# Gram stage: high and low part of an own tile interleaved per slot in SBUF, stored by halves of the slots

### What does this kernel compute?

```python
def layer(x, w_proj, fft_filter):
    y = einsum('oc,bchw->bohw', w_proj, group_norm(x, 32))     # 1x1 convolution
    yp = 8 x 8 patches of y
    f = rfft2(yp) * fft_filter                                 # per channel and frequency
    return x + irfft2(f)
x = layer(x, w0, f0)
x = layer(x, w1, f1)
```

### What was edited?

The two parts of an own tile lie slot by slot beside each other in SBUF, as they do in DRAM. Before, each part was one block of [64 slots, 192 channels] per partition, stored by one transfer with runs of 192 fp16 values (384 bytes); now a transfer carries both parts of 32 slots, one run of 24,576 bytes per partition. The bytes are the same. The two semaphores `low_stored` and `high_stored` become one, `tile_stored`, and every wait on it is for both transfers of a tile. The odd tiles' high part stays where it was.

```diff
-        high_low = sb("high_low", [P, 2, SLOTS, CH], F16)
-        low = high_low[:, 1]
+        high_low = sb("high_low", [P, SLOTS, 2, CH], F16)
+        low = high_low[:, :, 1, :]
...
         def high_of(n):
 
-            return high_other if n % 2 else high_low[:, 0]
+            return high_other if n % 2 else high_low[:, :, 0, :]
...
-        flat16 = high_low[:].rearrange("p a s c -> p (a s c)")
+        flat16 = high_low[:].rearrange("p s a c -> p (s a c)")
...
                     sp.wait_ge(dc_low, n + 1)
                     to = kept.ap()[TILE_ORDER[n]]
-                    sp.dma_start(to[:, :, 1, :], low).then_inc(low_stored, 16)
-                    sp.dma_start(to[:, :, 0, :], high_of(n)).then_inc(high_stored, 16)
+                    for h in range(2):
+                        slots = slice(SLOTS // 2 * h, SLOTS // 2 * (h + 1))
+                        sp.dma_start(to[:, slots], high_low[:, slots]).then_inc(tile_stored, 16)
...
                             if t and t % 2 == 0:
-                                act.wait_ge(high_stored, 8 * t)
+                                act.wait_ge(tile_stored, 16 * t)
...
                     if t % 2:
 
-                        dve.wait_ge(low_stored, 8 * (t + 1))
+                        dve.wait_ge(tile_stored, 16 * (t + 1))
...
-                sp.wait_ge(low_stored, 16 * OWN)
-                sp.wait_ge(high_stored, 16 * OWN)
+                sp.wait_ge(tile_stored, 32 * OWN)
```

More of the change, by code:

```diff
@@ L167, in build @@
         both_ready, w_high, w_low, w_turned = sem("both_ready"), sem("w_high"), sem("w_low"), sem("w_turned")
-        low_stored, high_stored, hl_in = sem("low_stored"), sem("high_stored"), [sem(f"hl_in{c}") for c in range(LOADS)]
+        tile_stored, hl_in = sem("tile_stored"), [sem(f"hl_in{c}") for c in range(LOADS)]
         mix_ready, mix_left, turned, inv_ready, o_done = (
```

### What did one profiled run look like?

How to read it: one execution, slowest core, us unless ns; L and a number is a source line. 1 busy time by engine, 2 the same in 40 slices (tenths; PEclk the granted TensorE clock), 3 DMA queues, 4 the chain that set the end, 5 groups by cost and what they waited for, 6 DMA issues and landing times. The chain is left out here.

```text
span 694.2 us, 15483 instructions; the slowest of 8 cores (678.4 to 694.2 us)
## 1 busy us (share of the span) xinstructions
PE 604.3 (87%) x6385; PEld 538.4 (78%) x6385; DVE 451.0 (65%) x980; ACT 378.3 (54%) x685; POOL 114.0 (16%) x100
## 2 busy tenths in 40 slices
PE   3298979997999979999988997998995996997873
PEld 3298979997999979999986875777972982992831
DVE  0376768985787857878896977971894175076070
ACT  5693573955839367593504701675565446446434
POOL 0330601406033140513371000000000000000000
PEclk9599989999999989999997998999999887787767
DMA  8699992899818996379667998996668997966327
GB/s 256 231 266 280 251 300 65 268 271 253 297 41 297 276 259 224 116 216 276 175 151 153 223 225 239 252 198 164 216 190 306 222 177 309 188 148 243 122 81 284
DMA packets 192878, 151.18 MB, mean 218 GB/s; under 512 B 167572, under 2 KB 172456, under 8 KB 191528
## 3 DMA queue, kind: packets, MB, share of 16 engines
q1 hardware_dynamic: 191672, 148.50, 80.7%
q10 hardware_dynamic: 1136, 1.68, 0.8%
HBM read 68.33 MB, written 56.68 MB: 180 GB/s over the span
## 5 line engine op out<-in xcount | busy, mean ns | idle before, releaser
L459 PE MATMUL ps<-region,big 128*128 128x128 f32 x1392 | 167.0, 284 | 16.5 <-DVE high_low L602 12.5
L459 PEld LDWEIGHTS ps<-region,big 128*128 128x128 f32 x1392 | 164.7, 200 | 17.7 <-issue 17.4
L1155 DVE STREAM_TRANSPOSE big<-big 128x1024 f32<-128x1024 f32 x48 | 102.4, 2239 | 100.7 <-ACT big L819 100.7
L945 PE MATMUL ps<-region,high_low 128*128 128x192 f16 x1280 | 124.4, 268 | 16.1 <-ACT wts L830 16.1
L945 PEld LDWEIGHTS ps<-region,high_low 128*128 128x128 f16 x1280 | 121.7, 107 | 21.0 <-issue 20.0
L361 ACT ACTIVATE region<-big 128x1024 f16<-128x1024 f32 x96 | 100.6, 1049 | 23.4 <-DMA big<-x_gram 23.1
L512 PE MATMUL ps<-region,high_low 128*128 128x64 f16 x512 | 98.6, 193 | 0.1
L819 ACT COPY big<-ps 128x384 f32<-128x384 f32 x128 | 61.4, 480 | 67.6 <-PE ps L945 67.6
L648 DVE SCALAR_TENSOR_TENSOR region<-ps,tscale,region 128x512 f32<-128x512 f32 x119 | 86.9, 747 | 16.7 <-PE ps L519 15.8
L964 PE MATMUL ps<-big,inv_sb 32*64 32x512 f32 x768 | 60.7, 699 | 8.5 <-DVE big L1155 4.8
L384 ACT ACTIVATE big<-ps 128x504 f16<-128x504 f32 x88 | 50.1, 589 | 25.6 <-PE ps L459 24.5
(11 more groups left out here) (204 smaller groups left out, 877.3 us busy)
## 6 DMA issues: line engine op xcount, KB each, us to landing
big<-x_gram SPq DMA_DIRECT2D x96, 512.0 KB, 6.9
kept<-high_low SPq DMA_DIRECT2D x8, 3072.0 KB, 20.1
out<-big SPq DMA_DIRECT2D x24, 512.0 KB, 3.8
out<-wts SPq DMA_DIRECT2D x24, 512.0 KB, 4.1
pre_turned<-high_low SPq DMA_DIRECT2D x4, 1536.0 KB, 21.2
high_low<-pre_turned SPq DMA_DIRECT2D x4, 1536.0 KB, 7.3
big<-by_frequency SPq DMA_DIRECT2D x1, 3264.0 KB, 15.6
big<-by_frequency SPq DMA_DIRECT2D x3, 768.0 KB, 20.6
```

Of the source, the lines that this page charges most:

```text
L459: mm = pe.matmul(psD[b % 4][:, P * q:P * (q + 1)], xring[:, i % XRING, 4 * (b % 2) + q, :], fwd_sb[:] if b < unscaled(t) else fwd_scale[:, ...
L945: mm = pe.matmul(dst, hl[:, s, x, :], W[:, k, w, :], start=(w == 0 and s > 0), stop=(w == WTILES - 1))
L1155: dve.transpose(v, v).then_inc(turned, 1)
```

### How long did it take before?

| | |
|---|---|
| Time, median of 3 runs | 691.98 us (691.56 to 694.46) |
| Profiled execution, its own time | 695.98 us |
| Its slowest core (core 5), span | 694.2 us |
| Spans of the 8 cores | 678.4 to 694.2 us |
| TensorE busy | 604.3 us (87%) |
| VectorE busy | 451.0 us (65%) |
| ScalarE busy | 378.3 us (54%) |
| Stores to `kept` | 8 of 3072 KB |
| DMA packets, of them under 512 B | 192878, 167572 |

### What was predicted before the run?

In the Gram stage TensorE is nearly always busy, stopping only when VectorE or ScalarE waits starve it. Four stops of 7.8 us, 31.2, minus 19.2 saved give 12 us slower, taken as 11: 703 us, range 691 to 712.

### What happened to the run time?

Run time went up by 2.8%.

The kernel got slower. Its median is 724.88 us (715.73 to 726.99, 4 runs; a fifth took 708.65) against 693.01 us (691.56 to 694.46) for the kernel before; the ratio is 1.0277, 95% interval 1.0179 to 1.0375, which leaves open whether the loss is more than 2%. The profiled execution took 715.73 us, against 695.98 us. (In some executions of every kernel here, the one before too, pairs of cores have a lower granted TensorE clock; they are in the medians, while the ratios leave the most disturbed executions out, so that this one compares 708.65 and 715.73 with the kernel before.)

The account below looks back on a forecast made before the run.

Parts of the forecast that it names:

- VectorE waits for 6.29 MB instead of 3.15: Gram stage, own tiles' stores: VectorE must wait for the whole tile, which lands 6.8 us later than it wants, four times.
- The pair lands after 22.7 us, at 326 GB/s: Own tile's store in 24 KB runs: 19.3 us at 326 GB/s plus 3.4 us start and landing, against 26.4 before.
- The stops for x go away: Odd tiles of the Gram stage: delay lets x loads land before ScalarE needs them, saving 6.4 us three times, 19.2 together.
- What a stop costs beyond its own length: TensorE at each own tile's store: 1.5 us added for its clock, about half a microsecond of bank slack; 7.8 us total.
- The way to the other side: Large runs at 380 GB/s land within 20 us; stops cost about 4 us four times, 19.2 saved: 689 us; faster 0.15.

### Why the prediction had the sign right and the size wrong

The main cause of the loss is that VectorE now waits until both transfers of an own tile have landed before it may write the next tile's low part, since each transfer holds half of that part. Before, the low part went first and alone, and landed just in time. That wait alone, put into the kernel before with nothing else changed, moved the end of the Gram stage from 363.7 to 401.0 us; the time was 746.83 us or more in all five executions, against 716.38 at most in 13 of the kernel before, though part of that came behind the stage, at a lower granted clock. The new layout alone, with the parts still stored one after the other, left the time where it was (ratio 0.9972, 0.9932 to 1.0011). The changed kernel lies between, 17.7 us later at the end of the stage, because its long runs land the tile earlier than the short ones do, 22.9 us after the issue instead of 26.4.

**VectorE waits for 6.29 MB instead of 3.15: right.** The prediction put each of the four stops at 6.8 us, 27.2 together; on the slowest core they were 9.3, 6.6, 7.4 and 4.6 us, together 27.9 (mean over the cores 25.5).

**The pair lands after 22.7 us, at 326 GB/s: right on average, by two errors that cancel.** VectorE could go on 24.1, 23.8, 23.3 and 20.6 us after the issue, 22.9 on average. The rate of the store is higher than the one taken. In the last own tile nothing runs beside it: its packets lie between 317.7 and 335.9 us, so 6.29 MB moved at 345 GB/s, and VectorE went on 1.5 us later. (The 203 GB/s of its last stretch is a store that ends inside it: the stretch from 334 to 335 us has 49, the next has none.) The Trainium skill, "DMA: Bandwidth & Descriptors", section Specifications, says that a transfer needs 512 bytes or more for line rate; the trace agrees, with 273 GB/s for the store in runs of 384 bytes against 345. The same section gives about 358 GB/s as the limit of HBM for one core; the mean of this store is below it, stretches of 4 us are above it (393 here, 442 on core 0), and for these the measurement decides. What the prediction left out is what runs beside the store in the other three tiles: SyncE now gives out a tile's store in 0.82 us where the short runs held it for over 10, so loads of x reach the engines before its last packets have gone. With those loads held back the first stop was 6.5 instead of 8.4 us on average, and the last own tile, which has no loads behind it, has the shortest stop. Why the first pair took longer than the last even then isn't known.

**The stops for x go away: right.** The prediction took 3 x 6.4 = 19.2 us as saved. It compared the distances from an own tile's last low slot to that of the odd tile behind it, 44.5 us in the first pair against 38.1 in the last. With half the store left out, on the cores whose clock stayed at 1.00, these distances are 37.0 us in the first pair and 38.2 in the next two, so on the slowest core the old stops had cost 7.4, 6.0 and 6.8, together 20.2 us; the mean over the cores is 16.2. ScalarE's waiting for x behind the first tile, 13.6 us before, is gone.

**What a stop costs beyond its own length: this step failed.** The prediction added 1.5 us for the clock and took off half a microsecond for the banks that TensorE can still fill, 1.0 us net per stop; it worked out neither from a row. Measured against the same undisturbed distances (38.1 in the last pair), the new stops cost 12.3, 9.7, 8.8 and 7.4 us on the slowest core, together 38.2 us; with 27.9 us of stops, 2.6 us each come on top (2.1 on average over the cores, and 2.3 in the kernel before with the longer wait). The half microsecond wasn't there at these stops: TensorE stood 27.8 us against VectorE's 27.9 (at the stops for x about 0.4 us each was absorbed, 12.5 us of stops against 13.6 of ScalarE's waits). The rest is the clock. After the first stop it is 0.50, the 1.2 GHz level, until 86 us and 0.74 in the next 4, and the stretches hold 18 matmuls in 3.88 us and 29 in 4 instead of 38 in 4; the 28 that are missing are 2.9 us of work, and this stop cost 3.0 beyond its 9.3. The trace of before had the truer number. TensorE stopped 12.5 us for x in three odd tiles and these lost 20.2, which is 2.6 us on top of each; but the prediction's baseline of 38.1, taken from the last pair, was too long by 1.1 for the first pair, whose loss is 7.4 and not 6.4. The sum becomes 38.2 - 20.2 = 18.0 us where 12 were predicted (and 11 taken). Averaged over the cores it is 34.0 - 16.2 = 17.8 us, and there the saving was over-estimated too.

**The way to the other side**, to a faster kernel, asked for a landing within 20 us, from 380 GB/s. Stretches of 4 us reach that rate, the whole store without anything beside it moved at 345, and even its 20.6 us were too late. Its price was low as well: it counted 4 us per stop and left out the 1.0 that the main sum has.

**The range, 691 to 712 us, ended too low, and the step above is only part of it.** With 18 us for the Gram stage the sum gives 710, still inside; one execution took 708.65 us. What carries the others out of the range was put at nothing. Of the 19.7 us between the profiled executions, 695.98 and 715.73, the Gram stage has 16.2 on the slowest core (367.8 to 384.0) and the later stages 3.5. The three executions of 724 to 727 us each have four cores whose mean granted clock is 0.88 to 0.90, against 0.92 to 0.93 on the others; the one of 715.73 has two such cores, the one of 708.65 none. What makes pairs of cores run so isn't settled. Executions more than 15 us above the shortest of their kernel are three of the changed kernel's five, two of 17 of the kernel before and three of 10 with the new layout alone; that is too few to show whether the change made them more frequent.

### What carries over to other kernels?

When two transfers free one buffer, ask what part of it each of them frees. A split by what the next writer needs first (the low part, all of it, first) hid a store of 26 us from a writer that came after 16; a split into equal, contiguous halves of everything was faster per byte, but left the writer waiting 4.6 to 9.3 us for its end, as every instruction of this writer goes over all slots and so needs both halves. Long runs pay only if the consumer's wait shrinks. Where both are wanted, a layout in which what is waited for is contiguous by itself, in DRAM too, is the thing to try; no run here did.

Price a stop of TensorE by its length plus what the next stretches at the lower clock lose, read from the number of matmuls in them, and take the baseline from the same tile without a stop, or from TensorE's own waits.

### What did the runs show of the hardware?

- A stretch of TensorE at a granted clock of 0.81, neither of its two levels of 1.2 and 2.4 GHz, while it was busy without a stop: 570 matmuls in 60 us on core 5 against 649 on core 6 at 1.00, with half the store left out. In the Gram stage it held over whole tiles in two of the six profiled executions, the one with half the store and the one with the loads held back, on cores 2 to 5 in the first and on all eight in the second; these took 718.18 and 733.5 us. It isn't tied to them: in the kernel before, core 5 was at 0.81 from 600 to 640 us, in the last stage, and in one execution with the new layout alone cores 0 and 1 had a mean of 0.815 over the whole span, and it took 747.74 us. The Trainium skill, "TensorE: Matmul & The Clock Gate", Part 1, states a peak-current limit at 81.2% that takes a whole die of four cores; the level agrees, but in the run with half the store cores 2 and 3 had it from about 220 us on while cores 0 and 1 of the same die stayed at 1.00 to 340 us. The clock that is lost so can outweigh the stops that a change removes: 15.1 us less in the Gram stage of four cores, and none of it in the slowest core's time.
- A store of 6.29 MB with 24 KB per partition and transfer moved at 345 GB/s with nothing beside it, against 273 with runs of 384 bytes; from issue to landing the mean over the four tiles is 6.29 / 22.9 = 275 GB/s, against 6.29 / 26.4 = 238 before. The second of the two 384-byte transfers of a tile held SyncE, which issues it, for 11.18 us; both transfers of 24 KB runs together took 0.82.
